# Counting one-hots on ScalarE, and one layer's running counts inside the other layer's edge loop

### What does this kernel compute?

```python
# layer 0: attention over edges, 4 heads
score = a_s[:, src] + a_d[:, dst] + aw_e[:, None] * elem[None, :] + ab[:, None]
w = jnp.exp(-jax.nn.relu(score / 20.0))
pooled = segment_sum(w[:, None] * feats[:, dst], src)       # for each head
out = pooled / segment_sum(w, src)[:, :, None]

# layer 1: messages with one of R = 200 relations for each edge
score = h[src] @ w_src + h[dst] @ w_dst + rel_emb[etype] @ w_rel
alpha = jnp.exp(leaky_relu(score))[:, None]
alpha = alpha / jnp.sum(alpha, axis=1, keepdims=True)
msg = (h[src] + rel_emb[etype]) @ weight_neighbor * alpha
agg = segment_sum(msg, dst)
```

### What does the change do?

Layer 1's 26 bucket one-hots and its scans leave the first stage. The one-hots go into layer 0's edge loop, two for each turn of four groups, for 13 turns; then two scans for each turn, for 8 turns; the seventeenth scan and the totals stand behind that loop. The bucket numbers get a buffer of their own, `keyb1`, that lives until then. In layer 1's edge loop the 200-wide one-hot of the edge types moves from VectorE (one comparison for each tile) to ScalarE, as relu(1 - |type - i|): four Abs operations and one Relu over all four tiles for each group.

```diff
     def pipeline(eng, ahead, behind, step, beside=None, turns=0, beside2=None, turns2=0):
...
+            if beside2:
+                with eng.Fori(1 + turns, 1 + turns + turns2) as q:
+                    for r in range(depth):
+                        step(None, (q, r))
+                        beside2(q, r)
...
-                es1.buckets(link, keyi, keyb, raw[:, 1, :], raw[:, 0, :])
+                es1.buckets(link, keyi, keyb1, raw[:, 1, :])
+                es1.pack(link, keyi, raw[:, 1, :], raw[:, 0, :])
                 link(v.tensor_copy(es1.field[:, :, 1], raw[:, 2, :]))
-                link(es1.runs(link))
...
-                    if nxt is not None and post.get("onehots"):
-                        post["onehots"](v, nxt, rows, S)
...
-                pipeline(dve, 2, 2, step)
+                pipeline(dve, 2, 2, step, post.get("dve_beside"), post.get("dve_turns", 0),
+                         post.get("dve_beside2"), post.get("dve_turns2", 0))
+                if post.get("dve_after"):
+                    post["dve_after"](dve)
...
                     if soon is not None:
                         indices(soon)
+                    if nxt is not None and post.get("counts"):
+                        post["counts"](act, nxt, rows, S)
...
+            HOT_TURNS, RUN_TURNS = NB // 2, NBLK // 2 + 1
...
+            def l1_hot(q, r):
+                if r % 2 == 0:
+                    b = (q - 1) * 2 + r // 2
+                    hold(nc.vector, "dve")
+                    nc.vector.tensor_scalar(es1.hot[:, :, bass.ds(b, 1), :].rearrange("p k a c -> p k (a c)"),
+                                            keyb1[:, :].rearrange("p (k c) -> p k c", c=CB),
+                                            iota[0:EP, bass.ds(b, 1)], None, ALU.is_equal).then_inc(bucket_marked, 1)
+            def l1_runs(q, r):
+                n = NB * CB
+                if r % 2 == 0:
+                    k = (q - (1 + HOT_TURNS)) * 2 + r // 2
+                    nc.vector.wait_ge(bucket_marked, NB)
+                    hold(nc.vector, "dve")
+                    at = bass.ds(k * n, n)
+                    nc.vector.tensor_tensor_scan(flat_run[0:EP, at], flat_hot[0:EP, at], flat_hot[0:EP, at],
+                                                 0.0, ALU.add, ALU.max).then_inc(block_run, 1)
...
-            def l1_onehots(v, at, rows, S):
+            def l1_counts(act, at, rows, S):
                 g, q, r = at
                 counts = rows[:, r, :, :].bitcast(BF16)
+                act.wait_ge(S["counted"], g)
+                hold(act, "act")
                 for t in range(TPG):
-                    ins = v.tensor_scalar(counts[:, t, T1:T1 + R], iota_b[:, :], etype1[:, bass.ds(g * TPG + t, 1)], None,
-                                          ALU.is_equal)
-                ins.then_inc(S["counted"], 1)
+                    ins = nc.scalar.activation(away[:, t, :], iota_b[:, :], ACT.Abs, scale=-1.0,
+                                               bias=etype1[:, bass.ds(g * TPG + t, 1)])
+                ins.then_inc(measured, 1)
+                back(act, S["summed"], g, DEPTH)
+                act.wait_ge(measured, g + 1)
+                nc.scalar.activation(counts[:, :, T1:T1 + R], away[:, :, :], ACT.Relu, scale=-1.0, bias=ones[:, 0:1])\
+                    .then_inc(S["counted"], 1)
```

More of the change, by code:

```diff
@@ L128, in ring, with pipeline @@
     def ring(G, depth):
-        def pipeline(eng, ahead, behind, step, beside=None, turns=0):
+        def pipeline(eng, ahead, behind, step, beside=None, turns=0, beside2=None, turns2=0):
             for s in range(-ahead, depth):
@@ L140, in pipeline @@
                         beside(q, r)
-            with eng.Fori(1 + turns, G // depth - 1) as q:
+            if beside2:
[3 more added lines that the diff above has]
+                        beside2(q, r)
+            with eng.Fori(1 + turns + turns2, G // depth - 1) as q:
                 for r in range(depth):
@@ L436, in keep_moves, with buckets @@
             self.rowed, self.row_stored = sem(tag + "rowed"), sem(tag + "row_stored")
-        def buckets(self, link, keyi, keyb, key, other):
+        def buckets(self, link, keyi, keyb, key):
             v = nc.vector
@@ L442, in buckets, with mark_buckets @@
             link(v.tensor_copy(keyb[:, :], keyi[:, :]))
+        def mark_buckets(self, link, keyb):
+            v = nc.vector
             for b in range(NB):
@@ L446, in buckets, with pack @@
             link(ins)
+        def pack(self, link, keyi, key, other):
+            v = nc.vector
             link(v.tensor_scalar(keyi[:, :], key, P - 1, None, ALU.bitwise_and))
@@ L459, in runs, with totals_of_runs @@
             link(ins)
+            return self.totals_of_runs()
+        def totals_of_runs(self):
+            v = nc.vector
             end = self.run[:, :, :, CB - 1]
@@ L709, in build @@
                    sb("tot1", [EP, NBLK, NB], BF16, c=c1))
+    keyb1 = sb("keyb1", [EP, EC], BF16, c=c1)
     with ExitStack() as c:
@@ L825, in _ @@
                 dve.wait_ge(loaded, 64)
-                es.buckets(link, keyi, keyb, raw[:, 0, :], raw[:, 1, :])
+                es.buckets(link, keyi, keyb, raw[:, 0, :])
+                es.mark_buckets(link, keyb)
+                es.pack(link, keyi, raw[:, 0, :], raw[:, 1, :])
                 link(v.tensor_copy(es.field[:, :, 1], elem[:, :]))
@@ L1059, in step @@
                 def step(s, dyn):
-                    soon, now = (locate(s, dyn, d) for d in (3, 0))
+                    soon, nxt, now = (locate(s, dyn, d) for d in (3, 2, 0))
                     if now is not None:
@@ L1197, in l0_product, with l1_totals @@
                 return pe.matmul(out[:, 0:A0], oh[:, r, t, :], rows[:, r, t, :], start=start, stop=stop)
+            HOT_TURNS, RUN_TURNS = NB // 2, NBLK // 2 + 1
+            assert NB % 2 == 0 and DEPTH == 4 and HOT_TURNS + RUN_TURNS <= GROUPS[0] // DEPTH - 2
+            bucket_marked, block_run = sem("l1_bucket_marked"), sem("l1_block_run")
+            def l1_hot(q, r):
[14 more added lines that the diff above has]
+                                                 0.0, ALU.add, ALU.max).then_inc(block_run, 1)
+            def l1_totals(dve):
+                n = NB * CB
+                at = slice((NBLK - 1) * n, NBLK * n)
+                nc.vector.tensor_tensor_scan(flat_run[0:EP, at], flat_hot[0:EP, at], flat_hot[0:EP, at],
+                                             0.0, ALU.add, ALU.max).then_inc(block_run, 1)
+                dve.wait_ge(block_run, NBLK)
+                es1.totals_of_runs()
             edge_phase(0, c, table0, A0, A0, acc0, H,
                        dict(sync=l0_sync, bulk=l0_bulk, score=(l0_own, l0_edge, l0_pair, l0_clamp), exp=l0_exp,
-                            payload=(l0_payload,), spread=True, product=l0_product))
+                            payload=(l0_payload,), spread=True, product=l0_product,
+                            dve_beside=l1_hot, dve_turns=HOT_TURNS, dve_beside2=l1_runs, dve_turns2=RUN_TURNS - 1,
+                            dve_after=l1_totals))
         with ExitStack() as c:
@@ L1823, in build @@
             inverse = sb("inverse", [P, 2, TPG], c=c)
+            pipeline, locate, back = ring(GROUPS[1], DEPTH)
             mine = sb("own_sum1", [P, 2, TPG], c=c)
             tail, own_summed, leaked = (sem("l1_" + n) for n in ("tail", "own_summed", "leaked"))
-            def l1_onehots(v, at, rows, S):
+            away = sb("away", [P, TPG, R], BF16, c=c)
+            measured = sem("l1_measured")
+            def l1_counts(act, at, rows, S):
                 g, q, r = at
                 counts = rows[:, r, :, :].bitcast(BF16)
+                act.wait_ge(S["counted"], g)
+                hold(act, "act")
                 for t in range(TPG):
-                    ins = v.tensor_scalar(counts[:, t, T1:T1 + R], iota_b[:, :], etype1[:, bass.ds(g * TPG + t, 1)], None,
-                                          ALU.is_equal)
-                ins.then_inc(S["counted"], 1)
+                    ins = nc.scalar.activation(away[:, t, :], iota_b[:, :], ACT.Abs, scale=-1.0,
[5 more added lines that the diff above has]
+                    .then_inc(S["counted"], 1)
             def l1_own(dve, v, at, rows, psA, sc, S, fetched):
@@ L1929, in build @@
             edge_phase(1, c, table1, T1 // 2, A1, acc1, 1,
-                       dict(onehots=l1_onehots, score=(l1_own, l1_pair, l1_leak, l1_shift), exp=l1_exp,
+                       dict(counts=l1_counts, score=(l1_own, l1_pair, l1_leak, l1_shift), exp=l1_exp,
                             payload=(l1_inverse, l1_share), product=l1_product,
```

### Where does the old version spend its time?

The page is one execution under the profiler, slowest core; times in us unless marked ns, Lnnn a source line. Parts: engine busy times, 40 slices in busy tenths (PEclk is TensorE's granted clock), DMA queues, the critical chain, the costliest instruction groups (busy, mean ns, idle before and its releaser), DMA issues. The chain is left out here.

```text
span 2545.2 us, 41027 instructions
## 1 busy us (share of the span) xinstructions
PE 1787.7 (70%) x9989; PEld 1323.2 (52%) x9989; DVE 1962.6 (77%) x5413; ACT 367.8 (14%) x1302; POOL 1377.7 (54%) x1250
## 2 busy tenths in 40 slices
PE   0699357777777745499999934666666666567997
PEld 0698234445444424489998923333333333335776
DVE  8987898888888866587777356788888888776395
ACT  0000100000000002012221214011111111014331
POOL 0486077777777720148888500777777777610200
PEclk9999766676777655699999967677787786667999
DMA  2000144554545551589998841777767777941001
GB/s 91 2 4 12 52 119 133 133 131 133 132 132 133 126 54 52 184 283 293 295 298 279 277 143 59 214 203 201 198 195 199 196 199 196 155 61 35 27 0 50
DMA packets 204203, 361.38 MB, mean 142 GB/s; under 512 B 37152, under 2 KB 111580, under 8 KB 203996
## 3 DMA queue, kind: packets, MB, share of 16 engines
q0 software_dynamic: 64000, 175.79, 27.5%
q1 hardware_dynamic: 139196, 181.82, 23.1%
q10 hardware_dynamic: 928, 2.75, 0.3%
HBM read 334.42 MB, written 25.84 MB: 142 GB/s over the span
## 5 line engine op out<-in xcount | busy, mean ns | idle before, releaser
L960 POOL DMA_INDIRECT e_rows<-table,e_gidx x952 | 925.1, 972 | 322.5 <-issue 277.7
L1197 PE MATMUL e_psO<-e_rows,e_oh 128*128 128x260 f32 x928 | 382.2, 570 | 34.6 <-DVE acc L1025 29.4
L1025 DVE TENSOR_TENSOR acc<-acc,e_psO 128x260 f32 (+1 forms) x708 | 349.7, 494 | 47.3 <-PE e_psO L1197 12.9
L1925 PE MATMUL e_psO<-e_rows,e_oh 128*128 128x456 bf16 x488 | 232.4, 476 | 149.9 <-DVE e_oh L1887 149.8
L1197 PEld LDWEIGHTS e_psO<-e_rows,e_oh 128*128 128x128 f32 x928 | 233.7, 274 | 123.8 <-DVE acc L1025 68.6
L1098 PE MATMUL e_psA<-e_own_of_unit,e_ohT 128*128 (+2 forms) x952 | 115.0, 179 | 210.1 <-DVE e_sc L1154 111.9
L1098 PEld LDWEIGHTS e_psA<-e_own_of_unit,e_ohT 128*128 128x128 bf16 x952 | 86.3, 99 | 328.6 <-issue 318.8
L640 POOL DMA_INDIRECT records<-ordered,s_chunk x68 | 122.0, 1793 | 119.2 <-ACT ordered L625 103.3
L1927 PE MATMUL e_psO<-e_rows,e_oh 128*128 128x256 bf16 x488 | 172.5, 353 | 0.0
L1926 PE MATMUL e_psO<-e_rows,e_oh 128*128 128x256 bf16 x488 | 171.9, 352 | 0.0
L1491 POOL DMA_INDIRECT ln_xn<-token_rows,slot_row x64 | 99.3, 1552 | 126.2 <-POOLq L102 104.8
(11 more groups left out here) (367 smaller groups left out, 3655.1 us busy)
## 6 DMA issues: line engine op xcount, KB each, us to landing
hot_run<-in_L_ffn_w_dram SPq DMA_DIRECT2D x107, 512.0 KB, 6.2
XN<-in_L_ffn_w_dram SPq DMA_DIRECT2D x85, 512.0 KB, 5.0
e_edge_row<-edge_rows SPq DMA_DIRECT2D x122, 256.0 KB, 4.3
e_rows<-table,e_gidx POOLq DMA_INDIRECT x952, 3.0
e_edge_row<-edge_rows SPq DMA_DIRECT2D x116, 128.0 KB
table<-frow SPq DMA_DIRECT2D x25, 192.5 KB, 2.2
table<-frow SPq DMA_DIRECT2D x25, 130.0 KB, 1.9
token_rows<-ln_xn SPq DMA_DIRECT2D x25, 128.0 KB, 1.7
```

Of the source, the lines that this page charges most:

```text
L960: pool.indirect_dma_start(out=rows[:, r, t, 0:width], out_offset=None, in_=table, in_offset=bass.IndirectOffsetOnAxis(ap=gidx[:, r, t:t + ...
L1025: v.tensor_tensor(d, d, psO[:, units * (r % (4 // units)) + j, 0:accw], ALU.add).then_inc(S["added"], 1)
L1197: return pe.matmul(out[:, 0:A0], oh[:, r, t, :], rows[:, r, t, :], start=start, stop=stop)
L1925: pe.matmul(out[:, 0:A1], lhs, row[:, 2 + 2 * D:T1 + R], start=start, stop=False)
```

### How long did it take before?

| | |
|---|---|
| median of three runs | 2547.16 us (2541.32 to 2551.01) |
| the profiled execution | 2546.9 us, span 2545.2 us |
| PE busy | 1787.7 us (70%) |
| DVE busy | 1962.6 us (77%) |
| ACT busy | 367.8 us (14%) |
| POOL busy | 1377.7 us (54%) |
| mean granted TensorE clock | 0.791 |

### Faster or slower?

Faster: a run takes 1.1% less time than it did.

The changed kernel takes 2519.33 us (median of four runs, 2518.37 to 2521.17) against 2546.7 us of the kernel before; the ratio is 0.9894, with a 95% interval of 0.9875 to 0.9914. It is 27 us faster, inside the predicted range of 2484 to 2526 us but 15 us above the 2504 us that were forecast.

What follows compares the result with a forecast made beforehand. VectorE was taken to bound the stretch before layer 0's edge phase, GpSimd's gathers layer 0's loop and, after the change, layer 1's; 2547 - 32 - 19 + 5 + 3 = 2504 us, between 2484 and 2526.

Steps and rivals of the forecast that it cites:

- One-hots and scans leave the first stage, 32 us off the path: Ahead of layer 0's edge phase: 26 one-hots (7.41 us), 17 scans (23.96 us) and about 1 us of totals leave VectorE's path.
- The moved one-hots hide in layer 0's loop: Layer 0's loop: two one-hots per turn add some 0.15 us a group, within VectorE's 0.55 us wait for each group.
- Two scans for each turn of four groups exceed VectorE's spare time in layer 0's loop and cost 5 us: Layer 0's loop: scans add 0.70 us a group over 32 groups, 0.15 us too much; about 5 us come back.
- The seventeenth scan and the totals behind the loop, 3 us: Behind layer 0's loop: the last scan and the totals add another 3 us.
- Gaps in layer 1's loop shrink to 0.305 us for each gather, and the gathers then hold the loop: Layer 1's loop: VectorE loses 54.5 us of 350, gaps fall from 0.344 to 0.305 us, then gathers set the pace.
- That this is worth 19 us: Layer 1's loop: the smaller gaps over 488 gathers give back 19 us and no more.
- ScalarE has room for five more operations of at most 3.3 us a group: Layer 1's loop: ScalarE waits 4.5 us a group for VectorE; five operations at 0.60 us copy cost take at most 3.3 us.
- The slower outcome that was named, 2608 us by a costly ScalarE: Layer 1's loop: groups take 6 us instead of 5.3, adding 85 us; slower by over 0.5% had chance 0.03.

### Why was the prediction right, and where its sizes were off?

The change made the kernel 27 us faster, where 43 us were forecast. The main cause is the earlier start: with layer 1's one-hots and scans gone from the first stage, the first gather of layer 0 starts 32.7 us earlier. Of that, 9 us were lost in the first edge phase because gathers stood still beside the moved scans, and some 3 us behind it; 11 us were won in the second edge phase. In the two traces the stages between took 5 us and the rest 1 us more, though the change does not touch them; that is inside the scatter of the stages between (650.3 to 659.1 us in kernels that do not differ there). The spans of the two profiled executions differ by 25.8 us, 17 us less than forecast: 8 us of the miss lie in the second edge phase, 4 us in the first and 6 us in stages that the change does not touch, while 1 us more than forecast was won ahead of and behind the first edge phase.

- *One-hots and scans leave the first stage, 32 us off the path.* Right: the first gather of layer 0 starts at 291.5 us instead of 324.2 us. The unpacking that stood behind them then waits only 0.84 us for its records. With the move of the one-hots and scans alone, the counting left on VectorE, the kernel took 2527.58 us against 2547.88 us, so the early start is kept.
- *The moved one-hots hide in layer 0's loop.* Right: over the 250 us in which the 26 one-hots run, the gathers are 0.6 us above 0.946 us each in all, and 0.8 us in the same stretch before.
- *Two scans for each turn of four groups exceed VectorE's spare time in layer 0's loop and cost 5 us.* The loss came, 9 us, but this was the wrong mechanism; that the forecast had a loss of this size in this place is luck. The gaps between gathers stayed at 0.305 us. What grew were gathers: the one that starts within a scan took up to 2.19 us instead of 0.95 us and ended 0.76 us after the scan, and the 16 gathers that met a scan make up the whole loss. With the second operand of the same scans read from PSUM, and the scans still 1.50 us long, the gathers were at 0.95 us again and the phase at 593.4 us instead of 601.7 us (592.5 us before), although VectorE then never waited for gathered rows between 590 and 752 us. Counting spare time on one engine missed what its instruction does to another.
- *The seventeenth scan and the totals behind the loop, 3 us.* Right: 2.7 us (24.3 us behind the last gather instead of 21.5 us).
- *Gaps in layer 1's loop shrink to 0.305 us for each gather, and the gathers then hold the loop.* Right for the steady part: there the gaps are at 0.304 us and VectorE waits for rows (25.0 us in 350 us, nothing before). With the counting left out from the fifth group on the phase took 641.9 us, about the 642 to 644 us of the changed kernel, so the counting costs this loop nothing any more.
- *That this is worth 19 us.* Too much: 10.9 us, and 12.8 us with the counting alone moved. This term was mis-sized: it spread the surplus of a 350 us window over all 488 gathers. At the start of the phase there was none to win, and at its end none could be won. The groups of GpSimd show both: in the kernel before, between 1610 and 1710 us and in the last 70 us,

```profile
L960 POOL DMA_INDIRECT e_rows<-table,e_gidx x79 | 77.5, 982 | 24.1 <-issue 21.3 <-PE e_psO L1927 1.8 <-ACT e_gidx L1056 0.9
...
L960 POOL DMA_INDIRECT e_rows<-table,e_gidx x45 | 44.8, 995 | 24.9 <-issue 12.8 <-ACT e_gidx L1056 12.1
```

and in the last 71 us of the kernel after:

```profile
L981 POOL DMA_INDIRECT e_rows<-table,e_gidx x45 | 43.1, 958 | 27.2 <-ACT e_gidx L1078 13.8 <-issue 12.8 <-PE e_psO L1997 0.6
```

  The first stands at 0.305 us a gap already (24.1 / 79); the last 45 gathers wait 0.55 us each before and 0.60 us after. Over the whole phase the gaps fell from 173.6 to 161.8 us while the gathers themselves grew by 0.8 us, and that is the 11 us. In the last 71 us the loop waits for rows: the DMA engines are busy 0.98 of that time while they move 141 GB/s, against 0.73 and 203 GB/s between 1750 and 2100 us, and VectorE waits 24.4 us for gathered rows. The kernel before shows the same (0.99 and 143 GB/s). Why the rows take longer there was not tried.
- *ScalarE has room for five more operations of at most 3.3 us a group.* Right: they take 2.5 us and leave it waiting 130.9 us in 350 us. The slower outcome that was named, 2608 us by a costly ScalarE, did not come.

### What carries over to other kernels?

Work that is moved beside gathers can be paid for in the gathers' own length, not only in the spare time of the engine that does it: look at the duration of the gather rows, not at their gaps alone. Here the long scans were cheaper with an operand in PSUM (1 us lost instead of 10 us) or in two pieces (3 us), and one one-hot against PSUM won 8 us in layer 1's loop; with all three against PSUM VectorE held the loop and its phase grew from 644 to 698 us. With the scans' operand and the one one-hot in PSUM together the kernel took 2501.44 us, 19 us less than the change as it was made. And a surplus seen in one window of a loop is counted for the part of the loop that shows it; the first and last groups are read separately.

### What did the runs show of the hardware?

- A gather of 128 rows took 0.946 us (median of either edge phase, before and after), with a gap of 0.305 us behind it where the gathers held the loop. If it started within a 1.50 us scan of two SBUF operands it ended 0.75 to 0.76 us after the scan's end, wherever in the scan it started, and took up to 2.19 us; beside the same scan with one operand in PSUM it took 0.95 us. The Trainium skill (SBUF — State Buffer, Who interferes with whom) says that a VectorE instruction with two SBUF inputs contends with a GpSimd instruction that reads SBUF; the trace agrees, if a gather counts as one.
- Gathers were longer beside three one-hots of 512 bf16 columns in a row as well: 20 us in layer 1's loop, 9 us with the one-hots in halves, 2 us with the last of the three against PSUM. The same section of the Trainium skill says that `tensor_scalar`, the operation of these one-hots, can run in a 2-port mode that contends with GpSimd; the trace agrees as far as the gathers' length goes, and no run shows the mode itself.
- The comparison of 128x512 bf16 with a PSUM column took 0.67 to 0.68 us, against 0.34 to 0.38 us for the one with a scalar operand from SBUF.
- Relation counts by ScalarE cost 0.45 us for a 128x200 Abs (four in a row 1.52 us) and 0.96 us for a 128x800 Relu, and layer 1's phase was not shorter without them (641.9 us).
